# A group normalisation's mean term moved from VectorE to ScalarE, and the normalisation moved behind other copies

**Profiler page.** How to read it: one execution, slowest core, us unless ns; L and a number is a source line. 1 busy time by engine, 2 the same in 40 slices (tenths; PEclk the granted TensorE clock), 3 DMA queues, 4 the chain that set the end, 5 groups by cost and what they waited for, 6 DMA issues and landing times. The chain is left out here.

```text
span 5246.2 us, 246193 instructions
## 1 busy us (share of the span) xinstructions
PE 4719.8 (90%) x103206; PEld 4230.2 (81%) x103206; DVE 3733.4 (71%) x5739; ACT 3277.3 (62%) x5654; POOL 2579.4 (49%) x2950
## 2 busy tenths in 40 slices
PE   7998999999999999999995798989889898988999
PEld 6887787787877878878885688888888888888999
DVE  5676676676766766767767888888888888883333
ACT  5666667666666667676773566666666666663332
POOL 6767757757577577575770333333333333330000
PEclk9999999999999999999997999999999999999999
DMA  1132131131311312313114222222222222227999
GB/s 58 53 105 60 55 111 53 53 111 53 108 58 53 111 53 61 105 53 111 55 57 141 65 64 80 68 76 77 67 80 64 80 69 75 78 66 314 420 420 398
DMA packets 609975, 556.28 MB, mean 106 GB/s; under 512 B 16996, under 2 KB 543332, under 8 KB 592612
## 3 DMA queue, kind: packets, MB, share of 16 engines
q1 hardware_dynamic: 609380, 547.21, 31.4%
HBM read 278.71 MB, written 268.44 MB: 104 GB/s over the span
## 5 line engine op out<-in xcount | busy, mean ns | idle before, releaser
L1275 DVE TENSOR_TENSOR Ml<-ring,Mh 128x1024 f16<-128x1024 f32 x1024 | 1198.9, 1217 | 201.9 <-ACT Mh L1242 194.0
L1242 ACT ACTIVATE Mh<-ring 128x1024 f16<-128x1024 f32 x1024 | 986.4, 1022 | 301.6 <-PE ring L1176 300.9
L1176 PE MATMUL ring<-wcur,b_hi 64*128 64x128 f16 x16384 | 748.8, 217 | 176.5 <-DVE Ml L1275 137.2
L267 POOL TENSOR_TENSOR A<-Af,A 128x788 f16<-128x788 f32 x512 | 861.6, 1683 | 41.4
L746 DVE SCALAR_TENSOR_TENSOR Y<-ring,Y 128x532 f16<-128x532 f32 x1024 | 681.0, 704 | 247.0 <-ACT Y L599 246.3
L599 ACT ACTIVATE Y<-ring 128x532 f16<-128x532 f32 x1024 | 581.1, 610 | 385.3 <-PE ring L367 376.7
L1176 PEld LDWEIGHTS ring<-wcur,b_hi 64*128 64x128 f16 x16384 | 610.2, 94 | 246.8 <-DVE Ml L1275 154.5
L1176 PE MATMUL ring<-wcur,b_lo 64*128 64x128 f16 x8192 | 716.3, 217 | 0.0
L367 PE MATMUL ring<-uth,A 64*128 64x138 f16 x12288 | 609.5, 224 | 55.5 <-issue 30.4
L265 POOL CAST A<-Af 128x788 f16<-128x788 f32 x512 | 429.9, 840 | 316.9 <-ACT Af L583 311.5
L761 DVE TENSOR_TENSOR Z<-ring,Z 128x1024 f16<-128x1024 f32 x256 | 313.4, 1224 | 380.5 <-ACT Z L612 380.5
(11 more groups left out here) (153 smaller groups left out, 10502.3 us busy)
## 6 DMA issues: line engine op xcount, KB each, us to landing
xb<-in_x SPq DMA_DIRECT2D x258, 256.0 KB, 2.9
x<-x1b SPq DMA_DIRECT2D x64, 1024.0 KB, 6.3
spec<-sp_out SPq DMA_DIRECT2D x256, 256.0 KB, 3.5
xin<-spec SPq DMA_DIRECT2D x128, 512.0 KB, 6.6
fd<-ft SPq DMA_DIRECT2D x128, 512.0 KB, 4.0
F<-fd SPq DMA_DIRECT2D x64, 1024.0 KB, 20.0
xq<-x SPq DMA_DIRECT2D x64, 1024.0 KB, 16.9
out<-yq SPq DMA_DIRECT2D x64, 1024.0 KB, 18.5
```

The lines of the kernel that those rows point to most:

```text
L267: pool.tensor_tensor(lo, Af[:, n], hi, ALU.subtract).then_inc(e_al, 1)
L1176: mm = pe.matmul(ring[:, UNIT_PAIR[n], t, 128 * k:128 * k + 128], b[r, z, 4 * u + k, :], wcur[r, z, w, :], start=(part == 0), stop=(part = ...
L1242: act.activation(hi, ps, ACT.Copy).then_inc(e_hi, 1)
L1275: dve.tensor_tensor(lo, ps, hi, ALU.subtract).then_inc(e_lo, 1)
```

**Old kernel.**

| what | us |
|---|---|
| time, median of 3 runs | 5245.45 (5242.88 to 5251.33) |
| profiled execution: its own time | 5247.99 |
| profiled execution: its span | 5246.2 |
| TensorE busy over the span | 4719.8 (90%) |
| VectorE busy | 3733.4 (71%) |
| ScalarE busy | 3277.3 (62%) |
| GpSimd busy | 2579.4 (49%) |
| TensorE busy in 30 to 2600 us, in the first stage | 2361.92 of 2570 |
| ScalarE busy in the same stretch | 1715.72 of 2570 |
| TensorE's granted clock in the same stretch | 0.97 |

**Task.**

```python
def _gn(v, G=32, eps=1e-5):
    g = v.reshape(B_, G, C_ // G, H_, W_)
    m = jnp.mean(g, axis=(2, 3, 4), keepdims=True)
    s = jnp.var(g, axis=(2, 3, 4), keepdims=True)
    return ((g - m) / jnp.sqrt(s + eps)).reshape(v.shape)
...
x = x + _L0_conv_ref(_gn(x), f)        # filter up by 2, leaky relu, filter down by 2, along both axes
x = x + _L1_conv_ref(_gn(x), ...)      # spectral layer: rfft2, contraction, irfft2
```

**Change tried.** The product that gives mean over deviation (`nmr`) leaves VectorE's list. ScalarE makes it instead, one column for each of the four images, with the reciprocal as its scale (`shift`). On ScalarE the normalisation (`ground`) and this product stand behind the copy of Z's high part and of the tails, ahead of the copy to G. On VectorE the reciprocal stands ahead of the statistics of the second layer's input.

```diff
@@ -582,6 +582,12 @@
                     wait(act, e_al, 2 * q)
                 act.activation(Af[:, n], ring[:, pr, :, 0:UPA], ACT.Copy).then_inc(e_af, 1)
 
+            def shift(h, par):
+                act.wait_ge(k_rs, h + 1)
+                for n in range(HALF):
+                    a = act.activation(nmr[:, par, n:n + 1], nhm[:, n:n + 1], ACT.Copy, scale=rstd[:, par, n:n + 1])
+                a.then_inc(k_nm, 1)
+
             def ground(q, k, half):
                 if k % HALF == 0:
                     act.wait_ge(k_nm, half + 1)
@@ -605,8 +611,6 @@
                     a_copy(q + 1, k + 1, 0, pr[R0])
                 if next_half is not None and k % HALF == 2:
                     root(next_half)
-                if half is not None:
-                    ground(q + 2, k + 2, half)
                 if down:
                     act.wait_ge(p_s3, q)
                     act.activation(Z[:, o, 0].rearrange("p t i h -> p t (i h)"), ring[:, pr[DN]], ACT.Copy
@@ -616,6 +620,10 @@
                 if up:
                     act.wait_ge(p_tl, q + 1)
                     act.activation(Yt[:, e, 0, :], ring[0:TR, pr[TF], 0, H:H + UPS], ACT.Relu).then_inc(e_yth, 1)
+                if next_half is not None and k % HALF == 2:
+                    shift(next_half, (k // HALF + 1) % 2)
+                if half is not None:
+                    ground(q + 2, k + 2, half)
                 if rows:
                     act.wait_ge(p_s5, q - 1)
                     act.activation(G[:, :, bass.ds(4 * j5, IMGS)],
@@ -648,6 +656,7 @@
             def first():
                 squares(0)
                 root(0)
+                shift(0, 0)
                 ground(0, 0, 0)
                 ground(1, 1, 0)
                 a_copy(0, 0, 0, pair_of(-1, R0))
@@ -697,9 +706,6 @@
                 if not isinstance(h, int) or h >= 2:
                     dve.wait_ge(e_g32, 4 * (h - 1))
                 dve.reciprocal(rstd[:, par, :], std[:]).then_inc(k_rs, 1)
-                dve.wait_ge(k_rs, h + 1)
-                carry(dve, carried[1])
-                dve.tensor_tensor(nmr[:, par, :], nhm[:], rstd[:, par, :], ALU.mult).then_inc(k_nm, 1)
 
             def batch_in(b):
                 dve.wait_ge(b_bn, QUADS * (b + 1))
@@ -749,13 +755,13 @@
                 if up:
                     y_low(0, U0)
                     y_low(1, U1)
+                if half is not None and k % HALF == 2:
+                    stats_out(half, (k // HALF + 1) % 2)
                 if rows:
                     dve.wait_ge(e_x1, q - 1)
                     carry(dve, carried[1])
                     dve.bn_stats(st2[:, bass.ds(j5, 1)].rearrange("p o v s -> p (o v s)"),
                                  x1b[:, (k - 2) % SLOTS].rearrange("p i w -> p (i w)")).then_inc(b_bn, 1)
-                if half is not None and k % HALF == 2:
-                    stats_out(half, (k // HALF + 1) % 2)
                 if down:
                     dve.wait_ge(e_zh, q)
                     dve.tensor_tensor(Z[:, o, 1].rearrange("p t i h -> p t (i h)"), ring[:, pr[DN]],
```

**Outcome.** Run time went down by 2.4%.

The change made the kernel faster: 5123.15 us, median of 4 runs (5107.92 to 5126.62), against 5244.94 us of the kernel before, run beside it; ratio 0.976, 95% interval 0.9738 to 0.9782. The profiled span went from 5246.2 to 5118.5 us, 127.7 us less.

The account below looks back on a forecast made before the run. TensorE was taken to set the first stage's pace, its one recurring gap being the wait for Z's low part. Keeping 1.55 of 1.8 us, times 60, saves 93 us: 5245.45 - 93 gives about 5152 us, range 5132 to 5195.

Parts of the forecast that it names:

- the wait for Z would vanish: First stage, every fourth step: low part of Z ready about two microseconds earlier, before TensorE asks; removes up to 106.7 us.
- this wait was TensorE's one recurring gap: First stage: TensorE's only recurring gap is waiting for the low part of Z, 106.7 us in 60 waits.
- 1.55 of 1.8 us per fourth step would be kept: TensorE's wait for the low part of Z: estimated gain 1.55 us of 1.8, times 60, is 93 us.
- The small waits: TensorE, at the start of the step after each fourth step: new waits of 0.2 to 0.3 us expected.
- The four columns of the product on ScalarE: Added on ScalarE per four images: four one-column operations, at most 0.86 us, within its former 2.2 us wait.
- the other steps would gain and lose nothing: Normalisation, about 0.82 us, moves into ScalarE's 0.65 us gap ahead of the copy to G; nothing counted there.
- the way to a slower end: Displaced normalisation delays Y's high parts: 0.6 us in some 240 steps, ending near 5282 us; chance of slower 0.06.
- the sum: Whole kernel: 5245.45 - 93 gives about 5152 us; at most 106.7 us of Z waits removable.
- VectorE's product, 1.20 us, belonged to the path: Fourth step: VectorE's mean-over-deviation product precedes ScalarE's normalisation, then Z's low part; TensorE resumes after 1.81 us.

**Why the prediction was wrong in its size.**

The time fell by 122 us, to 5123.15, where a gain of 93 us and 5152 us had been forecast, and it lies below the forecast's lowest time, 5132. The main cause of the gain is what was forecast: TensorE no longer waits 1.8 us in every fourth step for the low part of Z, since ScalarE makes the high part ahead of the normalisation; TensorE's gaps in the first stage fell by 87 us. What was left out is a second cost of the same wait: the half clock behind it, 40 us of TensorE's busy time.

- **That the wait for Z would vanish:** right. It went from 106.7 us in 60 waits to 0.7 us in one. With the order on ScalarE changed and nothing else, the kernel took 5103.5 us against 5238.7.
- **That this wait was TensorE's one recurring gap:** not so. Between 30 and 2600 us, 42 gaps put down to issue or to GpSimd's part of A took 84.5 us, and after the change 82.3 us.
- **That 1.55 of 1.8 us per fourth step would be kept:** near, a little high. New waits for the copy to G (14.8 us) and for the low parts of Y (10.7 us more) leave about 106.0 - 25.5 = 80.5 us, 1.34 us each. The small waits, 0.24 us, had the size expected, but most stand ahead of the product that needs the accumulator from which G is copied, not at the next step's start. The four columns of the product on ScalarE took 0.84 us, against at most 0.86 forecast.
- **That the other steps would gain and lose nothing:** right within the noise. With the normalisation moved in the fourth step only, the kernel took 5119.7 us. A delay of the high parts of Y in every step, the way to a slower end, did not come: TensorE's waits for the low parts of Y grew by 10.7 us in all.
- **The failed step is the sum: it priced the wait at its own length, and held that as the most to be had.** The slower products behind the wait stood in the sum at nothing, as if they ran at the same clock with or without it. Behind 33 of 60 waits TensorE's granted clock was 0.50, and the rest of one such step took 3.91 us, against 2.44 in a step at 1.00. TensorE's busy time fell by 40 us for the same products; with 87 us less of gaps that makes 127 of the 127.7 us by which the profiled span fell. The kernel before with surplus products in the gap, so that TensorE is not idle there, shows the clock's share apart: the wait's end stayed where it was, and the steps around it took 52 us less. (That run gained 90 us; some 47 us stand in another step, with shorter gaps whose cause is open.) The time at half clock fell by 71.7 us between 30 and 2600 us, less than the 112.6 us that had followed the waits for Z, since other gaps are now followed by more of it.
- **That VectorE's product, 1.20 us, belonged to the path:** right for the old order, but VectorE has no need to be rid of it. With the product on ScalarE and the old order the kernel took 5163.9 us; with the new order and the product on VectorE, 5103.5 us.

**What to carry to other kernels.**

In an engine's list, put an operation that waits for a slow chain behind those whose inputs come earlier and on which the pacing engine depends; who computes the late value mattered less here. Price a recurring gap of TensorE by two terms: its length, and the granted clock in the stretch behind it, read from the profile at that place. Here a wait cut from 1.8 to 0.93 us was no longer followed by half clock at all, but other gaps were followed by more of it, so the second term is not given back in full.

**What the runs showed of the hardware.**

The waits for Z, 1.78 us in the mean, were followed by half clock in 33 of 60 cases and not in the other 27; of 61 waits of 0.93 us in the mean none was. With the gap filled by surplus products no such stretch came behind it.

The 128x4 product took 1.17 us in the median on VectorE, though the one at the kernel's start, with no operation of GpSimd under way, took 0.16 us. In the kernel before, the other 63 of 64 ended 15 to 22 ns after the end of a subtraction that GpSimd had under way when they began, as in this step (timeline, VectorE and GpSimd):

```profile
1640.46 1.68 POOL L267 TENSOR_TENSOR A<-Af,A 128x788 f16<-128x788 f32 x1
...
1640.99 1.17 DVE L702 TENSOR_TENSOR nmr<-nhm,rstd 128x4 f32<-128x4 f32 x1
```

GpSimd's ends at 1640.46 + 1.68 = 1642.14, VectorE's at 1642.16. The Trainium skill says on its page "SBUF — State Buffer", in "Who interferes with whom", that a VectorE instruction with two inputs in SBUF contends with a GpSimd instruction that reads it, and that whoever came first goes on. The trace agrees: the product's length is the rest of GpSimd's operation. ScalarE's columns, which replace it after the change, took 0.279 to 0.295 us each and were not lengthened so.
